# Summing scanned states with the identities as weights and the states streaming, two tiles into two halves of a PSUM bank

**Profile.** The page is one execution under the profiler, slowest core; times in us unless marked ns, Lnnn a source line. Parts: engine busy times, 40 slices in busy tenths (PEclk is TensorE's granted clock), DMA queues, the critical chain, the costliest instruction groups (busy, mean ns, idle before and its releaser), DMA issues.

```text
span 199.4 us, 3339 instructions; the slowest of 8 cores (193.3 to 199.4 us)
## 1 busy us (share of the span) xinstructions
PE 177.1 (89%) x1237; PEld 146.6 (74%) x1237; DVE 131.9 (66%) x265; ACT 114.4 (57%) x230; POOL 93.8 (47%) x93
## 2 busy tenths in 40 slices
PE   7986995995998671999999999999899999999992
PEld 3565394384497571979888999998777899998462
DVE  6428359979987990326466777793963499429394
ACT  2004310294888999917448566557667796016680
POOL 6760006014047999251658577739695243403100
PEclk9999579799999998569999999999999999999968
DMA  2528800034000020020210111110110000100102
GB/s 36 97 36 196 200 4 0 0 83 134 5 7 0 2 92 18 0 53 0 56 52 0 56 53 53 55 55 0 56 54 0 0 3 0 39 5 0 39 3 79
DMA packets 8021, 8.08 MB, mean 41 GB/s; under 512 B 2802, under 2 KB 5348, under 8 KB 8004
## 3 DMA queue, kind: packets, MB, share of 16 engines
q1 hardware_dynamic: 7460, 7.82, 14.6%
q0 software_dynamic: 256, 0.03, 0.4%
q10 hardware_dynamic: 288, 0.01, 0.1%
HBM read 7.00 MB, written 0.85 MB: 39 GB/s over the span
## 4 chain that ended last, share of the span: by engine, by line
PE 61%; DVE 11%; ACT 9%; POOL 7%; SPq 4%; issue 3%; DMA 2%; another core or an unknown queue 1%; DVEq 0%; POOLq 0%; ACTq 0%
PE banks L1479 20%; PE banks L1460 20%; PE banks L1487 5%; PE banks L1291 4%; SPq L429 4%; POOL e L579 3%; POOL w L370 2%; PE banks L1315 2%; DMA aw_row<-in_alpha_w 2%; PE banks L1346 1%; PE banks L1521 1%; DVE xn L1035 1%; DVE up L1274 1%; DVE e L1185 1%
## 5 line engine op out<-in xcount | busy, mean ns | idle before, releaser
L1460 PE MATMUL banks<-bidiag,w 128*128 128x129 f32 (+1 forms) x384 | 54.5, 288 | 7.8 <-POOL w L370 4.3
L579 POOL TENSOR_TENSOR e<-e,c_wide 128x512 f32<-128x512 f32 x32 | 40.5, 1274 | 32.5 <-DVE e L1185 32.5
L1460 PEld LDWEIGHTS banks<-bidiag,w 128*128 128x128 f32 x384 | 47.9, 198 | 10.0 <-POOL w L370 4.4
L1185 DVE TENSOR_TENSOR_SCAN e<-banks,abar 128x512 f32<-128x512 f32 x32 | 38.9, 1215 | 23.3 <-PE banks L1460 23.3
L1479 PEld LDWEIGHTS banks<-fold,e 128*128 128x128 f32 x384 | 48.2, 196 | 2.2 <-issue 0.6
L1479 PE MATMUL banks<-fold,e 128*128 128x64 f32 x384 | 48.7, 273 | 0.0
L370 POOL TENSOR_TENSOR w<-s,bc 128x768 f32<-128x768 f32 x17 | 25.0, 1480 | 10.3 <-ACT bc L699 10.3
L1185 DVE TENSOR_TENSOR_SCAN banks<-banks,abar 128x512 f32<-128x512 f32 x16 | 19.5, 1221 | 8.7 <-PE banks L1460 8.7
L798 ACT ACTIVATE w<-s,bc 128x192 f32<-128x192 f32 x52 | 19.2, 441 | 0.0
L789 ACT ACTIVATE abar<-xT_lo,abias 128x512 f32<-128x512 f32 x16 | 11.5, 719 | 9.6 <-DVE e L1185 9.5
L529 POOL TENSOR_SCALAR rstd<-mv 128x4 f32<-128x4 f32 x4 | 0.8, 194 | 30.1 <-DVE mv L943 19.8
(11 more groups left out here) (228 smaller groups left out, 269.7 us busy)
## 6 DMA issues: line engine op xcount, KB each, us to landing
c_wide<-c_rows SPq DMA_DIRECT2D x32, 128.0 KB, 2.9
out_h<-xn SPq DMA_DIRECT2D x4, 192.0 KB, 2.0
w2raw<-in_ffn_w2T SPq DMA_DIRECT2D x1, 576.0 KB, 8.1
e<-in_var_ids SPq DMA_DIRECT2D x2, 256.0 KB
wraw_lo<-in_ffn_w1T SPq DMA_DIRECT2D x1, 384.0 KB, 3.3
aa_row<-in_alpha_a SPq DMA_DIRECT2D x1, 384.0 KB, 6.8
wraw_hi<-in_ffn_w1T SPq DMA_DIRECT2D x1, 192.0 KB, 3.5
feat<-in_tok_table,tok_sb POOLq DMA_INDIRECT x8
```

What stands on the lines that cost most here:

```text
L579: pool.tensor_tensor(e[:, tile % ER, :], e[:, tile % ER, :], c_wide[:, group % CR, :], ALU.mult).then_inc(weighed_by_pool, 1)
L1185: nc.vector.tensor_tensor_scan(e[:, tile % ER, :] if r < TG - 1 else v_bank(tile), v_bank(tile), abar[:, tile % AR, :], 0.0, ALU.add, ALU. ...
L1460: last = nc.tensor.matmul(v_bank(tile)[:, j * P:j * P + cols], w[:, group % WR, j, r].rearrange("p a d -> p (a d)"), bidiag[:, 0:cols], st ...
```

**Timings so far.**

| | before |
|---|---|
| median of 3 runs | 201.03 us (200.87 to 201.31) |
| the profiled execution | 201.31 us, span 199.4 us on the slowest core, 193.3 to 195.6 us on the others |
| PE busy | 177.1 us (89%) |
| DVE busy | 131.9 us (66%) |
| ACT busy | 114.4 us (57%) |
| POOL busy | 93.8 us (47%) |
| chain that ended last | PE 61%, DVE 11%, ACT 9%, POOL 7% |

**Task.**

```python
A_bar = (1.0 + half) / denom
B_bar = jnp.sqrt(dE) * B_sel[:, :, None, :] / denom
x_in = 0.5 * (x + x_prev)
Bx = B_bar * x_in[..., None]
_, all_h = lax.associative_scan(op, (A_bar, Bx), axis=1)     # a_r*h + b_r along the tokens
y = jnp.sum(C_sel[:, :, None, :] * all_h, axis=-1)           # over the 16 states
return y + D_param * x
# h1 = h0 + this; then h1 + ffn(layernorm(h1)), with 4-bit quantization by rounding
```

**Change tried.** The sum of a tile takes fold as the weights and streams e, in pieces of CHUNK = 256 tokens, into 64 partitions of a bank: channel blocks 0 and 1 of a group go to the lower and the upper half of one bank, the third blocks of two groups to the halves of another. So y collects with channels on the partitions; once a batch ScalarE draws both banks to SBUF and TensorE turns them to tokens on partitions. The skip product and h0 are added by GpSimd, kappa*s by VectorE, which also adds this rest to the turned sums. The banks of the third tiles and of y are laid out anew.

```diff
-    LAG = 5
+    CHUNK = 256
...
+        def own_bank(group):
+            return pre[1][:, 1, :] if group % 2 and group != GROUPS + 1 else v_ps[:, TG - 1, :]
...
         def y_of(j):
-            return e_ps[:, j // 2, (j % 2) * D:(j % 2 + 1) * D]
+            return e_ps[:, 2 + j // 2, (j % 2) * D:(j % 2 + 1) * D]
...
                     ("dve", 0): (("softplus", 1), ("sum_bc_last", 1), ("weigh_soft", 1)),
+                    ("dve", 13): (("add_start", 0),),
+                    ("dve", 40): (("add_start", 1),),
...
-                    ("pe", 13): (("add_neighbours_last", 1),),
-                    ("pe", 8): (("add_start", 0),),
-                    ("pe", 12): (("add_h0", 0),),
-                    ("pe", 16): (("add_skip", 0),),
-                    ("pe", 32): (("add_start", 1),),
-                    ("pe", 35): (("add_h0", 1),),
-                    ("pe", 37): (("add_skip", 1),)}
+                    ("pe", 13): (("add_neighbours_last", 1),)}
...
# GpSimd
                 pool.tensor_tensor(skip[b][:, :, :], xn[b][:, :, :],
                                    d_row[:, :].unsqueeze(1).broadcast_to([P, JB, D]), ALU.mult).then_inc(skip_done, 1)
-            for step, b in ((rstd_of_h0, 0), (rstd_of_features, 1), (rstd_of_h0, 1), (skip_terms, 0)):
+                pool.wait_ge(h0_done, 2 * (b + 1))
+                pool.wait_ge(skip_done, 2 * b + 1)
+                pool.tensor_tensor(skip[b][:, :, :], skip[b][:, :, :], h0[b][:, :, :], ALU.add).then_inc(skip_done, 1)
+            for step, b in ((rstd_of_h0, 0), (rstd_of_features, 1), (rstd_of_h0, 1)):
...
-                if group == 2:
-                    skip_terms(1)
+                if group == 1:
+                    skip_terms(0)
                 if group == 5:
                     scaled_input(1)
+                if group == GROUPS:
+                    skip_terms(1)
...
# ScalarE
+            def draw_y(b):
+                act.wait_ge(pair_summed, GROUPS * (b + 1))
+                nc.scalar.copy(y_rows[0], e_ps[:, 0, :]).then_inc(y_drawn, 1)
+                act.wait_ge(third_summed, GROUPS // 2 * (b + 1))
+                nc.scalar.copy(y_rows[1], e_ps[:, 1, :]).then_inc(y_drawn, 1)
...
# VectorE
+            def add_start(b):
+                dve.wait_ge(skip_done, 2 * (b + 1))
+                for j in range(JB):
+                    last = nc.vector.scalar_tensor_tensor(skip[b][:, j, :], s[b][:, j, :], kappa[b][:, j:j + 1], skip[b][:, j, :],
+                                                          ALU.mult, ALU.add)
+                last.then_inc(rest_done, 1)
+
+            def make_h1(b, half):
+                part = slice(2 * half, 2 * half + 2)
+                dve.wait_ge(rest_done, b + 1)
+                dve.wait_ge(y_turned, 2 * b + half + 1)
+                nc.vector.tensor_tensor(acc[b][:, part, :], e_ps[:, 2 + half, 0:2 * D].rearrange("p (j d) -> p j d", j=2),
+                                        skip[b][:, part, :], ALU.add).then_inc(h1_done, 1)
...
# TensorE
-                for j in range(JB):
-                    last = nc.tensor.matmul(y_of(j)[:, r * DH:(r + 1) * DH], e[:, tile % ER, j * P:(j + 1) * P], fold[:, :],
-                                            start=(k == 0 and j % 2 == 0), stop=(k == TILES - 1 and j % 2 == 1),
+            def add_up(tile, high, start, stop, cols):
+                half = slice(high * DH, (high + 1) * DH)
+                return nc.tensor.matmul(e_ps[half, tile % TG // 2, cols], fold[:, :], e[:, tile % ER, cols],
+                                        start=start and cols.start == 0, stop=stop, skip_group_check=True)
+            def chunks():
+                return [slice(at, at + CHUNK) for at in range(0, S, CHUNK)]
+            def add_pair_up(group):
+                b, g = divmod(group, GROUPS)
...
+                pe.wait_ge(weighed_by_pool, (TG - 1) * (group + 1))
+                for cols in chunks():
+                    for q in range(2):
+                        last = add_up(TG * group + q, q, g == 0, g == GROUPS - 1, cols)
+                last.then_inc(pair_summed, 1)
+            def add_thirds_up(group):
+                b, g = divmod(group, GROUPS)
+                pe.wait_ge(weighed_by_dve, group + 2)
+                for cols in chunks():
+                    for a in range(2):
+                        last = add_up(TG * (group + a) + TG - 1, a, g == 0, g == GROUPS - 2, cols)
+                last.then_inc(third_summed, 1)
+            def turn_y(b):
+                pe.wait_ge(y_drawn, 2 * (b + 1))
+                after(pe, h1_done, 2 * b)
+                for j in range(JB):
+                    nc.tensor.transpose(y_of(j)[:, 0:P], y_rows[0][:, j * P:(j + 1) * P], ident[:, :])
+                    last = nc.tensor.matmul(y_of(j)[:, P:D], y_rows[1][:, j * P:(j + 1) * P], fold[:, :], start=True, stop=True,
                                             skip_group_check=True)
-                last.then_inc(summed, 1)
-            def add_term(rows):
-                for half in range(2):
-                    nc.tensor.matmul(e_ps[:, half, 0:2 * D], ident[:, :], rows[:, 2 * half:2 * half + 2, :],
-                                     start=False, stop=False, skip_group_check=True)
+                    if j % 2:
+                        last.then_inc(y_turned, 1)
...
-                if k == LAG + 1:
-                    add_up(tile - LAG - 1)
-                if tile >= LAG and k != LAG:
-                    add_up(tile - LAG)
+                if tile >= 2 * TG and tile % TG == 0:
+                    add_pair_up(tile // TG - 2)
+                if tile >= 8 and (tile - 8) % (2 * TG) == 0:
+                    add_thirds_up((tile - 8) // TG)
+                if k == TURN_Y_AT:
+                    turn_y(0)
...
-            for tile in range(BATCH * TILES - LAG, BATCH * TILES):
-                add_up(tile)
+            add_pair_up(BATCH * GROUPS - 2)
+            add_pair_up(BATCH * GROUPS - 1)
+            add_thirds_up(BATCH * GROUPS - 2)
+            keep_clock(4, wq1_lo)
+            turn_y(LAST)
             keep_clock(48, wq1_lo)
```

More of the change, by code:

```diff
@@ L216, in lm_tower_kernel @@
         junk = xq_raw
+        y_rows = [lnd[b][:, :, :].rearrange("p j d -> p (j d)")[:, 0:S] for b in range(BATCH)]
         lnd_wide = up[:, 0:FC // 2, :].rearrange("p c t -> p (c t)").rearrange("p (j q a d) -> p j q a d", j=JB, q=TG, a=2)
@@ L304, in lm_tower_kernel @@
         weighed_by_dve = sem("weighed_by_dve")
-        summed = sem("summed")
-        started = sem("started")
-        y_copied = sem("y_copied")
+        pair_summed = sem("pair_summed")
+        third_summed = sem("third_summed")
+        rest_done = sem("rest_done")
+        y_drawn = sem("y_drawn")
+        y_turned = sem("y_turned")
+        h1_done = sem("h1_done")
         stat3_done = sem("stat3_done")
@@ L339, in turned, with before_in_bank @@
             return (pre[0][:, 0, :], pre[0][:, 1, :], side)[q] if b == 0 else (pre[1][:, 0, :], side, pre[1][:, 0, :])[q]
+        def own_bank(group):
+            return pre[1][:, 1, :] if group % 2 and group != GROUPS + 1 else v_ps[:, TG - 1, :]
+        def before_in_bank(group):
+            return (GROUPS if group == GROUPS + 1 else GROUPS + 1) if group in (GROUPS + 1, GROUPS + 2) else group - (
+                4 if group == GROUPS + 3 else 2)
         def v_bank(tile):
             group, r = divmod(tile, TG)
-            return pre[1][:, 1, :] if r == TG - 1 and group % 2 else v_ps[:, r, :]
+            return own_bank(group) if r == TG - 1 else v_ps[:, r, :]
         def y_of(j):
-            return e_ps[:, j // 2, (j % 2) * D:(j % 2 + 1) * D]
+            return e_ps[:, 2 + j // 2, (j % 2) * D:(j % 2 + 1) * D]
         def up_bank(c):
@@ L395, in turned_xq @@
             return e_ps[:, 2 + half, :].bitcast(bf16)[:, 0:S].rearrange("p (a t) -> p a t", a=2)
-        COPY_Y_AT, STATISTICS_AT, SHIFT_H1_AT, QUANT_H1_AT, ROUND_H1_AT, XQ_AT = 4, 6, 8, 8, 9, 10
-        UP_AT, SCALE_AT = (11, 12, 13, 14, 15, 16), (14, 17)
-        QUANT_AT, ROUND_AT, DOWN_AT, SCALED_AT = (16, 19), (17, 20), (21, 23), 22
+        DRAW_AT, TURN_Y_AT, STATISTICS_AT, SHIFT_H1_AT, QUANT_H1_AT, ROUND_H1_AT, XQ_AT = 3, 4, 5, 7, 7, 8, 9
+        UP_AT, SCALE_AT = (10, 11, 12, 13, 14, 15), (13, 16)
+        QUANT_AT, ROUND_AT, DOWN_AT, SCALED_AT = (15, 18), (16, 19), (20, 22), 21
         FRONT_AT = {("act", -6): (("sum_squares", 1),),
-                    ("act", -5): (("start_acc", 0),),
                     ("act", 1): (("clamp_last", 1), ("load_logarithms", 1), ("log_delta_last", 1),
@@ L410, in lm_tower_kernel @@
                     ("act", 14): (("copy_xsum", 1),),
-                    ("act", 17): (("start_acc", 1),),
                     ("dve", 0): (("softplus", 1), ("sum_bc_last", 1), ("weigh_soft", 1)),
+                    ("dve", 13): (("add_start", 0),),
+                    ("dve", 40): (("add_start", 1),),
                     ("pe", 6): (("turn_lnd_last", 0), ("turn_lnd_last", 1)),
```

(65 more changed lines are left out.)

**Forecast.** TensorE was taken to bound the loop, VectorE close behind. First batch about 9 us, second 2, GpSimd 1.8 back, tail equal: net about 9.5 us, giving 191.5 us, range 186 to 198.

**Effect.** The changed kernel takes 188.08 us (185.59 to 188.93, 12 runs) beside 200.95 us (199.91 to 204.18, 12 runs) of the kernel before in the same sessions.

What follows compares the result with a forecast made beforehand.

Steps and rivals of the forecast that it cites:

- TensorE bounds the loop, 1.79 us per tile: From 80 us: each state tile costs TensorE 0.95 us of bidiag products and 0.84 of sums; VectorE needs about 1.44.
- A pair at 1.1 to 1.2 us if the halves overlap: Sum of two tiles: eight 256-column passes of about 0.215 us, overlapped across array halves; saves 0.25 us per tile.
- TensorE relieved by some 17 us: Six skip-term additions off TensorE, some 9 us; cheaper sums 10 us over 39 tiles; turning y costs about 1.9 a batch.
- The skip terms alone give 4 us: If the halves do not overlap, moving the skip terms off TensorE alone gives about 4 us: 197 us.
- The first batch gives 9 us less 1.8 for GpSimd: First batch gains about 9 us; GpSimd's skip product plus addition, on the chain at 73.6 us, costs 1.8 more.
- The second batch gives 2 us: Second batch: VectorE is needed for 46 of the batch's 48 us, so only 2 us of TensorE's relief is granted.
- my way to a slower kernel: TensorE, waiting more on VectorE and drawn sums, falls to the low clock in further stretches: 204 us; slower 0.10.
- The tail about equal: Kernel's end: sum, draw, turn and add take about as long as the five lagging sums they replace.

**Why the prediction was right, and where it was not.**

The main cause is the overlap of the two halves. With the weights and the stream exchanged, two tiles' sums run in the two column halves of TensorE at the same time: 1.01 us for a pair, where the tiles as weights took 0.84 us each. With everything else of the change kept and both tiles of a pair sent into the same half, the sum took 1.87 us, tiles 12 to 24 took 25.4 instead of 20.2 us, and the kernel 198.77 us beside 201.32 of the kernel before (ratio 0.988, interval 0.967 to 1.008), where the change had 0.930. (A stretch such as tiles 12 to 24 runs from the start of VectorE's scan of the one to that of the other; the first batch is tiles 0 to 24, the second goes from there to the end of the last scan.) The exchange by itself would even have cost a little (1.87 us for what took 1.68). The Trainium skill's page "TensorEngine Tiling (Array Packing)", in its section "When to Use Tiling", names this exchange together with 2x column tiling where the streamed side is at most 64 wide, and its section "Theoretical Speedup" gives up to twice the speed. The trace agrees: the eight passes took 8 times 0.215 us in one half and 4 times that in two, and some 0.15 us around them remain in both cases, so that 1.87 became 1.01 us.

**TensorE bounds the loop, 1.79 us per tile: right for the first batch.** In tiles 12 to 24 TensorE was busy throughout before and after, and the stretch went from 26.3 to 20.2 us. The parts add up: 5.2 us of overlap (six sums at 0.86) and 2.6 us of two additions at 1.29 less 1.6 us for the dearer form of the sum and the transitions (six times 0.19, and 0.5 in the products between) make 6.2, measured 6.1.

**A pair at 1.1 to 1.2 us if the halves overlap: right in mechanism, a little too dear.** It took 1.01. Passes of one half start 0.215 us apart and don't overlap, as I said; four couples of one pass from each half, 7 to 14 ns apart, make up the sum, with some 0.15 us around them, less than I allowed. Issuing all passes of one tile before the other's changed nothing (186.53 us, ratio 0.927), so it is the halves and not the order that count.

**TensorE relieved by some 17 us: right, by a sum that doesn't come out.** Its parts (9 us of additions and 10 of sums, less 1.9 for turning y in each of two batches) make 15; TensorE's busy time fell by 17.6 us. Turning y took about 1.4 us a batch.

**The skip terms alone give 4 us: wrong.** With only these moved off TensorE the kernel took 200.85 us beside 200.54 of the kernel before, ratio 1.000 (0.995 to 1.005). They gave 2.6 us in tiles 12 to 24 and 3.7 in tiles 6 to 12, but the second batch grew from 54.1 to 60.0 us, where VectorE's additions let TensorE wait and its clock fall. With the whole change but no overlap the gain was about 2.5 us (198.77 beside 201.32), with an interval that includes none.

**The first batch gives 9 us less 1.8 for GpSimd: mis-sized.** It gave 11.0: 6.1 in tiles 12 to 24 and 4.9 in tiles 6 to 12. GpSimd's longer skip step did stand on the chain, as forecast, at about 3.7 us in place of 1.8. In tiles 6 to 12 the clock was at half for 6.8 to 10.2 us on every core before, and for 3.4 us on six of eight cores after. That gave a part: with 6.8 us at half the changed kernel took 17.2 us there and with 3.4 us 16.2. The larger part is not the clock's, as at the same 6.8 us of half clock the kernel before took 20.1 to 20.5 us; the kernel with only the terms moved took 17.2 to 17.6. So it came with the terms: one addition of 1.29 us, 2.56 at half clock, left TensorE there, and GpSimd's skip step moved ahead. These two were not told apart. Why the clock stays down for less time after the change was not tested.

**The second batch gives 2 us: wrong, it gave nothing (54.1 and 54.2 us).** The forecast had VectorE as the limit, needed for 46 of the batch's 48 us. But the batch took 54.1 us before, and VectorE was busy for 41.6 us of it before and 44.0 after, so it was never full over the whole batch. What took the gain were two things that the forecast priced wrongly or left out. The clock: TensorE, now waiting, fell from 2.4 to 1.2 GHz for 6.8 to 10.2 us within the second batch (in the execution with the passes issued tile by tile as well), where it had stayed at full clock before; filling two waits with idle products kept it up and gave 3.2 us of this stretch (51.0 us). That was my way to a slower kernel, which I held for unlikely; it happened, and ate a part of the gain. And the place of VectorE's new step: kappa*s took 2.4 us at tile 40, where VectorE was busy without a gap and TensorE waited for it; moved to tile 31, where VectorE waits 3.9 us anyway, it let the second batch end after 50.0 us. The shared bank of three third tiles, which makes TensorE wait 2.9 us, was not it: with that wait removed the batch took 53.7 us, and TensorE waited longer a few tiles later (3.3 us instead of up to 1.0).

**The tail about equal: right.** From the last scan to the end it is 26.7 us before and 26.1 after; without the overlap it was 29.6.

The forecast point owes its closeness in part to luck, as two errors offset each other: the first batch gave 3.8 us more than the 7.2 granted to it, the second 2 us less than granted. (The forecast's terms, 9 and 2 less 1.8, make 9.2 us, where it went on with 9.5.)

Three things stay open: how the two effects in the second batch add, since each experiment kept the clock up in the last tiles; how much of the time of the changed kernel with 3 us more ScalarE work (191.04 us) is ScalarE's own, as its two cores with 13.7 us of half clock took 56.9 us for the second batch and the other six 54.0; and why the two kernels that shorten the second batch by 3.2 and 4.2 us in the trace show so little of it in the time (ratios 0.929 and 0.925 beside 0.930).

**What to carry to other kernels.**

Where a product has at most 64 output columns, make the small side the weights and send two such products to the two halves of a bank: here two tiles' sums cost 1.01 us instead of 1.68. The exchange alone doesn't pay: with both tiles in one half the same sum cost 1.87 us. That TensorE is busy doesn't suffice either. In tiles 12 to 24 it was, and the gain came in full, with VectorE close behind in the end (16.9 of 26 us busy before, 19.3 of 20 after); from tile 31 on TensorE had been busy for 39.3 of 40 us as well, and nothing was gained. And when an engine is relieved, look for its new waits in the trace: here TensorE paid for them twice, by the wait and by the half clock that came with it, and idle products in the wait or a step moved off the engine it waits for gave 3.2 and 4.2 us of the traced loop back.

**What the runs showed of the hardware.**

The order of issue within a pair made no difference: with the passes issued tile by tile, passes still started in couples, 13 ns apart, and only with both tiles in one half did they start singly.

Changing between products with 128 and with 64 weight columns costs time: about 0.2 us passes from the last 128-column pass to the first 64-column pass, and 0.31 from the last couple to the next product, where passes otherwise follow each other at 0.11 and 0.215 us.

One and the same VectorE instruction took from 0.39 to 1.62 us (eight of them, median 0.41). It reads two inputs in SBUF; the long ones run beside GpSimd's weighing of a tile or its building of w (core 0, timeline):

```profile
83.02 3.62 DVE L1206 SCALAR_TENSOR_TENSOR skip<-s,kappa,skip 128x192 f32<-128x192 f32 x4
83.18 1.36 POOL L589 TENSOR_TENSOR e<-e,c_wide 128x512 f32<-128x512 f32 x1 [0.53 <-DVE e L1190]
84.52 1.59 POOL L383 TENSOR_TENSOR w<-s,bc 128x768 f32<-128x768 f32 x1
```

Four of them took 3.62 us together instead of four times 0.41 (4.6 us where the step was moved to tile 31), and GpSimd's two took about 0.1 us longer than their usual 1.27 and 1.48. The Trainium skill's page "SBUF — State Buffer", section "Who interferes with whom", says that a VectorE instruction with two inputs in SBUF contends with a GpSimd instruction that reads SBUF, and that the order of issue decides which of the two is blocked; the trace agrees, with 0.39 against up to 1.62 us.
